# Attention with a mixture of experts: score products on 32 array rows, expert products in plain float32

**Profiler page.** How to read it: one execution, slowest core, us unless ns; L and a number is a source line. 1 busy time by engine, 2 the same in 40 slices (tenths; PEclk the granted TensorE clock), 3 DMA queues, 4 the chain that set the end, 5 groups by cost and what they waited for, 6 DMA issues and landing times.

```text
span 1441.4 us, 22742 instructions
## 1 busy us (share of the span) xinstructions
PE 1314.6 (91%) x6122; PEld 760.8 (53%) x6122; DVE 959.7 (67%) x1864; ACT 941.2 (65%) x1646; POOL 495.9 (34%) x644
## 2 busy tenths in 40 slices
PE   3679999998899999998899999998999999965997
PEld 2435444443456665664456665664456665533775
DVE  8478887888765666667766666668766666214786
ACT  2324666665567777774567777775577777852875
POOL 3011000000045565650055565650055655640222
PEclk8757999999899999999999999999999999995999
DMA  5821101102031210202031210203031211111222
GB/s 149 269 103 40 30 3 29 29 3 60 3 86 33 71 32 30 72 18 76 3 86 33 71 35 27 72 18 75 16 72 33 70 47 33 47 50 43 75 73 73
DMA packets 59083, 78.84 MB, mean 55 GB/s; under 512 B 8836, under 2 KB 41400, under 8 KB 58968
## 3 DMA queue, kind: packets, MB, share of 16 engines
q1 hardware_dynamic: 58968, 77.50, 19.1%
HBM read 58.46 MB, written 18.49 MB: 53 GB/s over the span
## 4 chain that ended last, share of the span: by engine, by line
PE 48%; issue 23%; POOL 12%; DVE 10%; DMA 3%; ACT 2%; SPq 1%; POOLq 0%; DVEq 0%; ACTq 0%
PE ps L485 13%; PE ps L527 11%; PE ps L547 10%; POOL mid_lo L1218 6%; DVE mxp L849 5%; POOL accT L1202 3%; PE ps L495 3%; PE ps L497 3%; PE ps L496 3%; POOL qk_lo L249 1%; SPq L407 1%; POOL qk_hi L248 1%; DMA k_dram<-qk_lo 1%; PE ps L614 1%; PE ps L645 1%
## 5 line engine op out<-in xcount | busy, mean ns | idle before, releaser
L849 DVE TENSOR_REDUCE mxp<-ps 128x1 f32<-128x512 f32 x1024 | 669.5, 685 | 294.0 <-PE ps L485 288.2
L743 ACT ACTIVATE probs<-ps 128x512 f32<-128x512 f32 x1024 | 571.6, 601 | 333.3 <-PE ps L547 330.4
L485 PE MATMUL ps<-K,Q 128*128 128x512 f32 x1024 | 463.5, 459 | 33.4 <-DVE mxp L849 27.6
L547 PE MATMUL ps<-Q,K 128*128 128x512 f32 x1024 | 412.2, 404 | 2.6 <-ACT probs L743 2.6
L485 PEld LDWEIGHTS ps<-K,Q 128*128 128x128 f32 x1024 | 199.4, 195 | 329.1 <-DVE mxp L849 233.3
L1218 POOL TENSOR_TENSOR mid_lo<-x_all,mid_hi 128x512 fp32r<-128x512 f32 x192 | 247.6, 1290 | 285.1 <-ACT x_all L734 282.9
L527 PE MATMUL ps<-probs,V 128*32 128x512 f32 x2048 | 278.5, 620 | 3.0 <-DVE oT L885 1.8
L547 PEld LDWEIGHTS ps<-Q,K 128*128 128x128 f32 x1024 | 196.4, 192 | 48.6 <-ACT probs L743 17.7
L734 ACT ACTIVATE mid_hi<-ps,b1T 128x512 fp32r<-128x512 f32 x192 | 132.3, 689 | 15.7 <-PE ps L497 0.3
L734 ACT ACTIVATE x_all<-ps,b1T 128x512 f32<-128x512 f32 x192 | 131.0, 682 | 0.0
L1202 POOL TENSOR_TENSOR accT<-accT,x_all 128x512 f32<-128x512 f32 x64 | 86.1, 1345 | 103.0 <-DVE x_all L879 103.0
(11 more groups left out here) (191 smaller groups left out, 1025.3 us busy)
## 6 DMA issues: line engine op xcount, KB each, us to landing
w_raw<-in_L_ffn_W SPq DMA_DIRECT2D x68, 256.0 KB, 3.2
x_all<-route_dram SPq DMA_DIRECT2D x33, 512.0 KB, 4.6
Q<-q_dram SPq DMA_DIRECT2D x64, 104.0 KB
K<-k_dram SPq DMA_DIRECT2D x64, 104.0 KB
q_dram<-qk_hi SPq DMA_DIRECT2D x8, 512.0 KB, 4.7
k_dram<-qk_hi SPq DMA_DIRECT2D x8, 512.0 KB, 6.0
o_dram<-oT SPq DMA_DIRECT2D x128, 18.0 KB
x_all<-in_L_attn_x SPq DMA_DIRECT2D x4, 512.0 KB, 6.7
```

The lines of the kernel that those rows point to most:

```text
L485: mm(bank(to), Q[p][:, P * nt:P * (nt + 1)], K[p][:, j, HALF * mh:HALF * (mh + 1)], start=True, stop=True).then_inc(sig("max_scores"), 1)
L547: mm(bank(b_bank(s)), K[p][:, j, P * mt:P * (mt + 1)], Q[p][:, HALF * half:HALF * (half + 1)], start=True, stop=True).then_inc(sig("scores ...
L743: act_fn(probs[:, s % 8, :], bank(b_bank(s)), ACT.Exp).then_inc(sig("exps"), 1)
L849: red(mxp[:, nt, mh, j:j + 1], bank(at), X, ALU.max).then_inc(sig("maxed"), 1)
```

**Starting point.**

| | before |
|---|---|
| measured time, median | 1444.21 us |
| span of the profiled execution | 1441.4 us |
| TensorE busy | 1314.6 us (91%) |
| VectorE / ScalarE / GpSimd busy | 959.7 / 941.2 / 495.9 us |
| from the third to the fourth staging of V (an attention group) | 223.33 to 277.69 us |
| from the seventh to the eighth (the second ffn group of a batch) | 491.63 to 571.59 us |
| the tail, 1340 to 1428 us: TensorE busy, granted clock | 82.10 of 88 us, 1.00 |

**Computes.**

```python
x   = L0_attn_x                                   # (4, 1024, 128) float32
mod = (silu(c) @ wmod) -> sa, ca, ga, sb, cb, gb  # ga, gb: sign kept, size at least 0.25
h = layernorm(x) * (1 + ca) + sa
q, k, v = split(h @ Wqkv)                         # 16 heads of 8 columns
attn = softmax((q k^T) * SCALE / 0.72 * alpha + beta) * gamma
v = v * (1 + ka(mean q, mean k))                  # a small network on the means
x = x + ga * (concat_heads(attn @ v) @ Wproj + bproj)
h = layernorm(x) * (1 + cb) + sb
t = h @ W_in + b_in
route = top-2 of softmax(t @ W_gate + b_gate) over 8 experts, normalised
mid  = relu(einsum('nd,edh->neh', t, W1) + b1)    # per expert 128 -> 512
eout = einsum('neh,ehd->ned', mid, W2) + b2       # per expert 512 -> 128
x = x + gb * ((sum over e of route * eout) @ W_out + b_out)
```

**Patch.** The score and max products read only the 26 rows of their own head, and K loses its zero slabs; the max product of a step takes the head two places on from the score product's. The expert products are one float32 product each of the loaded weights; the splitting of weights, of t and of the hidden values into rounded part and rest goes, and with it one of two Relu passes. The weights of the next expert are loaded once the last product of the one in their buffer is done, where it was once they were split.

```diff
-        K = [sb(f"K{i}", [P, GH, N], F32R) for i in range(2)]
+        K = [sb(f"K{i}", [P, N], F32R) for i in range(2)]
...
+        def head_rows(j):
+            return slice(32 * j, 32 * j + ROWS)
+        def max_head(a_i):
+            return (a_i + 2) % GH
...
-        def split_piece(eng, ch, u, piece):
-            size = (DM + CH * C) // PIECES
-            part = slice(piece * size, (piece + 1) * size)
-            ch.link(eng.tensor_copy(w_hi[:, u, part], w_raw[u][:, part]))
-            m = eng.tensor_tensor(w_lo[:, u, part], w_raw[u][:, part], w_hi[:, u, part].bitcast(F32), ALU.subtract)
...
-                    sp.dma_start(K[p][32 * j:32 * j + ROWS, j, :].bitcast(F32), k_dram[head]).then_inc(sig("qk_loaded"), 16)
+                    sp.dma_start(K[p][32 * j:32 * j + ROWS, :].bitcast(F32), k_dram[head]).then_inc(sig("qk_loaded"), 16)
...
+            def used(e, b):
+                sp.wait_ge(sig("w2_done"), b * ALL_UNITS + (e + 1) * (UNITS // 2) + CREDIT["w2_done"])
...
-                        if step % per == per // 2:
-                            e = step // per + 2
-                            sp.wait_ge(sig(f"w_split{e % 2}"), b * NG + e // 2 + (e % 2))
+                        if step % per == 4 and step > per:
+                            e = step // per + 1
+                            used(e - 2, b)
                             load_expert(e % E, e % 2)
...
             def score_max(a_i, to, p):
-                nt, mh, j = a_i // 8, a_i // 4 % 2, a_i % 4
-                mm(bank(to), Q[p][:, P * nt:P * (nt + 1)], K[p][:, j, HALF * mh:HALF * (mh + 1)],
+                nt, mh, rows = a_i // 8, a_i // 4 % 2, head_rows(max_head(a_i))
+                mm(bank(to), Q[p][rows, P * nt:P * (nt + 1)], K[p][rows, HALF * mh:HALF * (mh + 1)],
                    start=True, stop=True).then_inc(sig("max_scores"), 1)
...
-            def in_parts(to, w, w_other, x, x_other, start, stop):
-                mm(to, w, x, start=start, stop=False)
-                mm(to, w_other, x, start=False, stop=False)
-                return mm(to, w, x_other, start=False, stop=stop)
...
-                in_parts(bank(to), w_hi[:, u, w], w_lo[:, u, w], t_hi[:, tok], t_lo[:, tok], True, True).then_inc(sig("w1_done"), 1)
+                mm(bank(to), w_raw[u][:, P * c:P * (c + 1)], t_sb[:, HALF * th:HALF * (th + 1)],
+                   start=True, stop=True).then_inc(sig("w1_done"), 1)
...
-                pe.wait_ge(sig("mid_split"), fi * UNITS + q + 1)
+                pe.wait_ge(sig("relus"), fi * UNITS + q + 1 + CREDIT["relus"])
...
-                in_parts(bank(to), w_hi[:, u, w], w_lo[:, u, w], hi[:, q % depth, :], lo[:, q % depth, :], c == 0, c == CH - 1).then_inc(sig("w2_done"), 1)
+                mm(bank(to), w_raw[u][:, DM + C * c:DM + C * (c + 1)], hidden[:, q % depth, :],
+                   start=c == 0, stop=c == CH - 1).then_inc(sig("w2_done"), 1)
...
-                    mm(bank(b_bank(s)), K[p][:, j, P * mt:P * (mt + 1)], Q[p][:, HALF * half:HALF * (half + 1)],
+                    mm(bank(b_bank(s)), K[p][head_rows(j), P * mt:P * (mt + 1)], Q[p][head_rows(j), HALF * half:HALF * (half + 1)],
                        start=True, stop=True).then_inc(sig("scores"), 1)
...
-                for dst in slots:
-                    m = act_fn(dst[:, q % depth, :], bank(at), ACT.Relu, bias=bias)
-                m.then_inc(sig("relus"), 1)
+                act_fn(hidden[:, q % depth, :], bank(at), ACT.Relu, bias=bias).then_inc(sig("relus"), 1)
...
-                nt, mh, j = a_i // 8, a_i // 4 % 2, a_i % 4
+                nt, mh, j = a_i // 8, a_i // 4 % 2, max_head(a_i)
...
-                        sub(mid_lo[:, u % 2, :], mid[:, u % 2, :], mid_hi[:, u % 2, :].bitcast(F32), ALU.subtract).then_inc(sig("mid_split"), 1)
-                            split_weights(e % 2, piece, b * (NG * 32) + (e // 2 + 1) * 32, b * ALL_UNITS + 8 * (e - 1) + 2)
```

More of the change, by code:

```diff
@@ L45 @@
 ALL_UNITS = NG * UNITS
-PIECES = 4
 TAIL = 4
@@ L73 @@
 S = dict(load=0, invert=10, heads=18, project=20, residual=22, moments=24, variances=26, root=27, norm=29,
-         turn=31, modulate=33, w_in=35, t=37, t_low=39, logits=41, shift=43, exps=44, probs=45, first=46,
+         turn=31, modulate=33, w_in=35, t=37, logits=41, shift=43, exps=44, probs=45, first=46,
          second=48, weights=50, turn_route=53, route_rows=54, store_route=55, mix_b2=56, start_sums=58)
@@ L85 @@
 UP_EVERY = 3
-CREDIT = {"exps": 8, "w2_done": 2, "pv_done": 2, "o_moved": 1, "relus": 1, "w_split1": 1, "moe_taken": 1, "moe_added": 2, "x_turned": 1, "lo_ready": 1, "v_kept": 1, "qk_stored": 1, "wout_done": 1, "stored": 1, "o_stored0": 1, "o_stored1": 1}
+CREDIT = {"exps": 8, "w2_done": 2, "pv_done": 2, "o_moved": 1, "relus": 1, "moe_taken": 1, "moe_added": 2, "x_turned": 1, "lo_ready": 1, "v_kept": 1, "qk_stored": 1, "wout_done": 1, "stored": 1, "o_stored0": 1, "o_stored1": 1}
 class Chain:
@@ L172, in build @@
         eps_col = sb("eps_col", [P, 1]); qk_scale = sb("qk_scale", [P, 2]); credit = sb("credit", [P, len(CREDIT) + 1])
-        pool_wait = sb("pool_wait", [P, 1])
         x_all = sb("x_all", [P, B * NT, C]); v_all = sb("v_all", [P, NI, NT, GH * HD])
@@ L204, in build @@
         w_raw = [sb(f"w_raw{i}", [P, DM + CH * C]) for i in range(2)]
-        w_hi, w_lo = qk_hi, qk_lo
         b1s = [sb(f"b1s{i}", [P, 2, CH]) for i in range(2)]
-        mid_hi = sb("mid_hi", [P, 2, HALF], F32R); mid_lo = sb("mid_lo", [P, 2, HALF], F32R)
+        mid = sb("mid", [P, 2, HALF])
         x_space = x_all[:, :, :].rearrange("p t c -> p (t c)")
@@ L212, in build @@
         weighted = x_space[:, 2 * N:3 * N].rearrange("p (i n) -> p i n", i=2)
-        mid = x_space[:, 3 * N:4 * N].rearrange("p (i n) -> p i n", i=2)
-        tail_hi, tail_lo = (K[0][:, 2 * i:2 * i + 2, :].rearrange("p a (b n) -> p (a b) n", n=HALF) for i in range(2))
         tail_mid = probs[:, 0:TAIL, :]
@@ L223, in build @@
         st2 = sb("st2", [P, NT, 6]); mv2 = sb("mv2", [P, NT, 2]); sd2 = sb("sd2", [P, NT])
-        t_raw = oc
-        t_hi = sb("t_hi", [P, N], F32R); t_lo = sb("t_lo", [P, N], F32R)
+        t_sb = sb("t_sb", [P, N])
         lg = sb("lg", [P, NT, E]); pr = sb("pr", [P, NT, E]); g0 = sb("g0", [P, NT, E])
@@ L239, in a_bank @@
             return (0, 1, 5)[A_BANK[s]] if kind == "attention" else s % 2
+        def head_rows(j):
+            return slice(32 * j, 32 * j + ROWS)
+        def max_head(a_i):
+            return (a_i + 2) % GH
         def tiles(i):
             return ps[:, i, :].rearrange("p (t c) -> p t c", c=P)
-        def split_piece(eng, ch, u, piece):
-            size = (DM + CH * C) // PIECES
-            part = slice(piece * size, (piece + 1) * size)
-            ch.link(eng.tensor_copy(w_hi[:, u, part], w_raw[u][:, part]))
-            m = eng.tensor_tensor(w_lo[:, u, part], w_raw[u][:, part], w_hi[:, u, part].bitcast(F32), ALU.subtract)
-            if piece == PIECES - 1:
-                m.then_inc(sig(f"w_split{u}"), 1)
         def over_experts(t):
@@ L445, in batch @@
                     main(b * NG + (NG + g), g % 2, "ffn", g, b, last and g == NG - 1)
+                used(E - 1, b)
+                load_expert(1, 1)
                 finish(b)
@@ L453, in _ @@
             load_route(0, B - 1)
-            with sp.Fori(0, NG) as g:
+            with sp.Fori(0, NG - 1) as g:
                 fi = g + (NI - NG)
@@ L457, in _ @@
                 sp.dma_start(route_bc[1], row(route_dram[g * 2 + 1], P)).then_inc(sig("route_loaded1"), 16)
[L459 to L462, removed]
+                used(g * 2, B - 1)
+                load_expert(g * 2 + 2, 0)
                 sp.wait_ge(sig("moe_taken"), fi * 4 + 3)
-                sp.dma_start(route_bc[0], row(route_dram[(g * 2 + 2) % E], P)).then_inc(sig("route_loaded0"), 16)
+                sp.dma_start(route_bc[0], row(route_dram[g * 2 + 2], P)).then_inc(sig("route_loaded0"), 16)
+                used(g * 2 + 1, B - 1)
+                load_expert(g * 2 + 3, 1)
+            sp.wait_ge(sig("moe_taken"), (NI - 1) * 4 + 1)
+            sp.dma_start(route_bc[1], row(route_dram[E - 1], P)).then_inc(sig("route_loaded1"), 16)
             finish(B - 1)
-            sp.wait_ge(sig("route_loaded0"), (NI + 1) * 16)
+            sp.wait_ge(sig("route_loaded0"), NI * 16)
             sp.wait_ge(sig("stored"), B * 16 + 1)
-            sp.wait_ge(sig("w_loaded0"), 32 * (NI + 1))
-            sp.wait_ge(sig("w_loaded1"), 32 * (NI + 1))
+            sp.wait_ge(sig("w_loaded0"), 32 * NI)
+            sp.wait_ge(sig("w_loaded1"), 32 * NI)
             sp.wait_ge(sig("qk_loaded"), 128 * NI)
@@ L501, in expert_up, with expert_down @@
                 if q % 8 == 0:
-                    pe.wait_ge(sig(f"w_split{u}"), fi + 1 + u)
+                    pe.wait_ge(sig(f"w_loaded{u}"), fi * 32 + 32)
                 pe.wait_ge(sig("relus"), fi * UNITS + q + 2 - depth)
-                w, tok = slice(P * c, P * (c + 1)), slice(HALF * th, HALF * (th + 1))
```

(54 more changed lines are left out.)

**Outcome.** The kernel now needs 9.7% more time.

The changed kernel took 1581.42 us (median of five runs, 1580.31 to 1589.03) against 1444.21 us (1440.94 to 1445.38), a ratio of 1.0971 with a 95% interval of 1.0942 to 1.1000 (of the two medians alone, 1.095). The profiled execution had a span of 1587.2 us.

A forecast was written before the change was run, and what follows sets the result against it. The prediction took TensorE's order of work to bound the groups, with TensorE alone counting in the tail. From 1444 us, attention -28, posts -10, ffn -27 and tail +18 gave 1397, raised to 1405 for waits; range 1345 to 1475.

The forecast's parts named there:

- The sum: Whole kernel: 1444 - 28 - 10 - 27 + 18 = 1397 us, raised to 1405; its ffn part was -0.14 us per triple.
- Products of different heads overlap: Score products: those of different heads run side by side on their own rows, six taking 0.5 us where they took 1.38.
- Attention falls to VectorE's pace: Attention: the cycle of four steps falls from about 3.04 us to VectorE's 2.6; 64 cycles times 0.44 give -28 us.
- Post groups -10 us: The three post groups: perhaps 10 us less together.
- ffn groups -27 us for nine: ffn groups: -0.14 us for each of 192 triples of steps, -27 us, counting expert products, shape changes and score products.
- the term for changes of shape: ffn groups: four more changes between 32-row and full shape per three steps cost about 0.1 us each.
- Tail (the last batch's experts alone) +18 us: Tail: TensorE alone counts; 128 products times 0.17 us, less its few waits, add 18 us.
- The rival: Products of different row groups don't overlap, attention gains nothing, each triple pays 0.74 us: about 1600 us; slower had 0.29.
- the weaker form: Weaker form of the rival: the array with few active rows also gets the lower clock for stretches, some 1480 us.

**Why the prediction was wrong.**

I forecast 1405 us with a range of 1345 to 1475, and faster with a chance of 0.66; the kernel took 1581 us, and is slower.

**Main cause: TensorE's clock.** The sum took every duration from a stage at the full clock and assumed it for stages whose score products now had 26 rows for 128; that the clock would stay at its upper level there is the step that failed. With the score products on 26 rows, attention (the four groups of the first batch, which run alone) ran at a granted clock of 0.51 (1.2 GHz) where it had 1.00 (2.4 GHz), and took 275.8 us for 202.4; the three post groups (score products beside the layer's middle) together took 42 us more (88.9, 99.6 and 88.5 us for 78.5, 79.7 and 76.4), at 0.56, 0.56 and 0.62 where they had 0.91 to 0.94. That is 116 of 146 us between the two profiled spans. Four runs show that it is the clock, and that the clock goes with the 26-row products. The row products alone, without the float32 ones, gave 274.0 us and 0.51 in attention, and 1571.5 us in all; the float32 products alone left attention at 203.6 us and 1.00, and took 1492.7 us. Adding one useless product of 128 rows to every fourth step brought the clock to 0.95 and made the kernel 13 us faster; the same product with 26 rows left it at 0.51 and made it 84 us slower, with TensorE 93% busy.

**Products of different heads overlap: right.** Four of them start within 0.01 us. The Trainium skill says so too, in "TensorE: Matmul & The Clock Gate", section "Measured speedup vs the span model", with 3.07 times for four tiles of 32 rows. By the trace of this case the four did finish in the time of one (0.50 us each at the full clock), but only six of the eight products of four steps start so close together; the last two wait for VectorE to free one of three banks.

**Attention falls to VectorE's pace, 2.6 us for four steps and -28 us in all: near at the clock that it assumed, by an estimate, and the sign came out wrong.** With one short product of 128 rows added to every fourth step, the kernel went back and forth between the clocks, and its cycle of four steps less that product was 2.70 us at 2.4 GHz; against 3.04 us before, 64 cycles of that would be -22 us. At 1.2 GHz the changed kernel's cycle was 4.24 us, which is +77 us. There VectorE's 2.48 us of work were not the bound: it waited 1.75 us of the cycle for products. But TensorE waited 0.36 us for it as well, for a bank, and both lie on one chain: from the upper to the lower clock its product with V goes from 0.99 to 1.87 us and its last pair from 0.43 to 0.80, while VectorE's part of it stays at 0.75.

**Post groups -10 us: wrong in sign**, +42 us for three, by the same clock; with the row products alone the first two took 90.3 and 94.7 us.

**ffn groups -27 us for nine: wrong in sign, +26.5 us, by the term for changes of shape.** These groups run six score products and two expert products in each triple of steps. I took 0.1 us for each change between 32-row and full-array products; it is 0.2. A pair of score products side by side held TensorE for 0.43 us, four of them also for 0.43 us, and a float32 product between two such bursts 1.05 us where it takes 0.86 in the tail. So the saving of two products in place of one after another was spent on leaving and entering the full shape. The nine groups grew by 4.5, 4.2 and 17.8 us a batch, at the full clock. The sum with 0.2 for 0.1 gives +0.26 us for each of the 192 triples, +50 us, more than the 26.5 measured. The kernel before had waits and changes of its own that the sum left standing: three of its groups took 244.3 us, where their products at 0.23 us and those with V at 1.0 us come to 225, an estimate. How much of them went wasn't measured. In the last batch the forecast also missed that the saving ends with the max products, while each single score product between float32 ones still pays for its changes of shape. The float32 products alone cost 13.0 us in the first batch, and the row products gave 8.5 us of that back. The Trainium skill, in "TensorEngine Tiling (Array Packing)", section "Key Properties", says that changing the tiling mode drains TensorE; this trace agrees, with 0.2 us for each change.

**Tail (the last batch's experts alone) +18 us: right in sign, over-sized.** It grew by 10 us, to 112. The float32 products run 0.86 us apart there, as the sum had it, but the tail before was not bound by TensorE alone: it took 102 us for 128 x 0.69 = 88 us of products, and the waits for splits and Relu that made up most of the rest are gone.

**The rival was near in time and wrong in cause.** It had 1600 us if the products of different heads didn't overlap. They overlap; what came was the weaker form that I put beside it, the lower clock in stages of such products, and I gave it 1480 us, 100 us too little, within a chance of 0.29 for slower. That the rival's 1600 lies near the 1581 is luck. The profile before did show the price of the clock: the parts of an expert product were 0.43 us apart at the start of the tail and 0.23 us soon after.

Of the 146 us between the two spans, attention and the post groups make 116, the ffn groups 26.5 and the tail 10; the start was 5.5 us shorter, and the middle of the last batch (45.7 us before, 46.1 after) and the end make up the rest.

What stays open is what lies between 26 and 128 rows, as no such number was tried. The two added products differ in rows and also in that the one of 26 rows needs no change of shape beside the score products. The runs on 26 rows also took the max products' heads in another order, and no run has the one without the other.

**What to carry to other kernels.**

Packing small products into rows of the array made the stages longer here wherever the granted clock fell: look at the granted clock of each stage after such a change, before anything else, and price the stage at both clocks beforehand. Count the changes of array shape as 0.2 us each, at the full clock, so a burst of packed products between full-array work has to replace more than two of 0.23 us each to pay. Count the banks too: with three for the max products, the fourth of a cycle waited for VectorE. And one float32 product takes longer than three float32r ones (0.86 against 0.69 us), so dropping a split pays only where the engines that made it were the bound.

**What was not expected of the hardware.**

The clock stayed at 1.2 GHz for 276 us while TensorE showed 90% busy (248.8 of 275.8 us). The Trainium skill, in "TensorE: Matmul & The Clock Gate", section "What's actually happening", says that the default is throttled and that a busy TensorE releases it; in this case attention stayed at 0.51 with TensorE 90% busy, and at 93% with a 26-row product added, where a 128-row product added to every fourth step gave 0.95 at 86%. Useless work can pay: 64 float32 products of 1.05 us each, whose result nobody reads, made the kernel 13 us faster. And with a single float32r product in each cycle the clock went back and forth within one execution, 1.00 in one stretch of 20 us and 0.50 in another. The times of that kernel spread over 21 us (1558.47 us at a mean clock of 0.856 to 1579.27 at 0.840) where most others spread over less than 14.
